# Moving the first feed-forward work of three token blocks to other steps of the attention's tail

## What was changed

On each engine, calls are moved to another n, and nothing else is changed. Unit 0: `x_normal` 11 to 13 and `x_magnitude` 15 to 16 (ACT), `x_start` 13 to 14 and `x_round` 16 to 17 (DVE), `x_T` 17 to 18 (PE) and 18 to 19 (ACT). Unit 2: `first_product` 28 to 31 (PE), `x_normal` 38 to 39 and `x_magnitude` 40 to 41 (ACT), `x_start` 39 to 40 and `x_round` 41 to 42 (DVE). Unit 1 keeps its places.

```diff
--- before.py
+++ after.py
@@ -2239,14 +2239,14 @@
                     first_product(0)
                 if n == 12:
                     first_product(1)
-                if n == 17:
+                if n == 18:
                     x_T(0)
                 if 19 <= n < 27:
                     gate_or_up(0, n - 19)
-                if n == 28:
-                    first_product(2)
                 if n == 30:
                     x_T(1)
+                if n == 31:
+                    first_product(2)
                 if 32 <= n < 40:
                     gate_or_up(1, n - 32)
             turn(1, opened=True)
@@ -2289,11 +2289,11 @@
                 for n in fills(z):
                     fill_and_magnitude(n)
                 n = z - tail
-                if n == 11:
+                if n == 13:
                     x_normal(0)
-                if n == 15:
+                if n == 16:
                     x_magnitude(0)
-                if n == 18:
+                if n == 19:
                     x_T(0)
                 if 20 <= n < 28:
                     leave(0, n - 20, plain=True)
@@ -2309,9 +2309,9 @@
                     h_magnitude(0)
                 if 33 <= n < 41:
                     leave(1, n - 33, plain=True)
-                if n == 38:
+                if n == 39:
                     x_normal(2)
-                if n == 40:
+                if n == 41:
                     x_magnitude(2)
             gate(1)
             hidden_T(0, 0)
@@ -2369,15 +2369,13 @@
                     variances_a(0)
                 if n == 11:
                     roots_a(0)
-                if n == 13:
+                if n == 14:
                     x_start(0)
-                if n == 14:
                     variances_b(0)
                     first_sum(1)
                     first_stats(1)
-                if n == 16:
+                if n == 17:
                     x_round(0)
-                if n == 17:
                     variances_a(1)
                 if n == 20:
                     roots_b(0)
@@ -2401,9 +2399,9 @@
                     h_scaled(0)
                 if n == 38:
                     roots_a(2)
-                if n == 39:
+                if n == 40:
                     x_start(2)
-                if n == 41:
+                if n == 42:
                     x_round(2)
             turn(2, opened=True)
             for i in range(3, fd.turns):
```

## What the kernel has to compute

```python
x = x + tanh(g_xattn[0]) * L0_xattn(layernorm(x), ctx)    # 16 heads, softmax, the 52 keys of least column sum pruned
x = x + tanh(g_ffn[0])   * L0_ffn(layernorm(x))           # fp4 blocks: wdn(silu(gate) * up), 256 -> 704 -> 256
x = x + tanh(g_xattn[1]) * L1_xattn(ctx, layernorm(x))    # linear attention, then a layer norm
x = x + tanh(g_ffn[1])   * L1_ffn(layernorm(x))           # int8 rounding per token and per channel
```

## Where the time went without the edit

| | |
|---|---|
| time, median of 3 runs | 1216.34 us (1213.14 to 1218.12) |
| the profiled execution | 1213.14 us, span 1211.1 us |
| PE busy | 997.9 us, 82% |
| DVE busy | 1013.7 us, 84% |
| ACT busy | 935.9 us, 77% |
| POOL busy | 163.6 us, 14% |
| mean granted TensorE clock | 0.98 |

### One profiled run, no edit

How to read it: one execution, slowest core, us unless ns; L and a number is a source line. 1 busy time by engine, 2 the same in 40 slices (tenths; PEclk the granted TensorE clock), 3 DMA queues, 4 the chain that set the end, 5 groups by cost and what they waited for, 6 DMA issues and landing times.

```text
span 1211.1 us, 17973 instructions
## 1 busy us (share of the span) xinstructions
PE 997.9 (82%) x5672; PEld 476.7 (39%) x5672; DVE 1013.7 (84%) x2009; ACT 935.9 (77%) x2135; POOL 163.6 (14%) x183
## 2 busy tenths in 40 slices
PE   7888999967777677777777778998999999999974
PEld 5554556511111111111111111335677777767652
DVE  6887677788889888889888887567999999999965
ACT  5456565489999999999999998776567667766744
POOL 2221231020000000000000000101232222222212
PEclk9999999989999999999999999989999999999985
DMA  9730653042211222111223101101111211110001
GB/s 308 180 114 1 200 149 104 19 123 38 39 27 34 45 45 45 33 31 29 44 46 80 33 20 35 37 9 40 53 36 36 62 44 36 49 48 27 18 18 35
DMA packets 77906, 71.80 MB, mean 59 GB/s; under 512 B 13754, under 2 KB 71412, under 8 KB 77812
## 3 DMA queue, kind: packets, MB, share of 16 engines
q1 hardware_dynamic: 77812, 70.65, 22.2%
HBM read 42.83 MB, written 27.28 MB: 58 GB/s over the span
## 4 chain that ended last, share of the span: by engine, by line
PE 42%; ACT 39%; issue 9%; DVE 9%; DMA 0%; POOL 0%; ACTq 0%; DVEq 0%
ACT ea L1322 19%; ACT prob L1336 15%; PE ps_a L1598 13%; PE ps_b L1556 8%; PE ps_v L1556 3%; DVE nmax L1223 2%; PE ps_c L1571 2%; PE ps_a L1607 2%; PE ps_c L1632 1%; PE ps_v L1195 1%; PE ps_b L760 1%; PE ps_v L735 1%; PE ps_b L701 1%; PE ps_b L1146 1%; PE ps_c L1179 1%
## 5 line engine op out<-in xcount | busy, mean ns | idle before, releaser
L1322 ACT ACTIVATE ea<-ps_a,nmax 128x512 f32<-128x512 f32 x512 | 362.7, 748 | 72.2 <-DVE nmax L1223 72.2
L1223 DVE TENSOR_REDUCE nmax<-ps_a 128x2 f32<-128x1024 f32 x256 | 313.7, 1225 | 52.7 <-PE ps_a L1146 51.4
L1336 ACT ACTIVATE prob<-ps_b 128x1024 f32<-128x1024 f32 x214 | 236.1, 1103 | 0.0
L1146 PE MATMUL ps_b<-q_st,k_st 52*128 52x512 f16 x512 | 105.8, 391 | 137.7 <-ACT prob L1336 129.6
L1146 PEld LDWEIGHTS ps_b<-q_st,k_st 52*128 52x128 f16 x512 | 26.1, 93 | 364.2 <-ACT prob L1336 303.9
L1598 PE MATMUL ps_a<-wgu,xT 128*128 128x352 f32 x512 | 166.2, 465 | 3.4 <-ACT xT L1761 2.1
L1195 PE MATMUL ps_v<-prob,v_in 128*16 128x512 f32 x1024 | 135.5, 600 | 11.9 <-DVE att L1290 11.5
L1179 PE MATMUL ps_c<-ea,rz 128*32 128x512 f32 x1024 | 137.2, 608 | 0.0
L1322 ACT ACTIVATION_READ_ACCUMULATOR ea<-ps_a,nmax 128x1 f32 x512 | 135.8, 265 | 0.0
L1598 PEld LDWEIGHTS ps_a<-wgu,xT 128*128 128x128 f32 x512 | 92.9, 191 | 48.9 <-issue 7.0
L1773 ACT ACTIVATE ea<-ps_a 128x352 f32<-128x352 f32 x128 | 59.7, 467 | 59.1 <-PE ps_a L1598 58.7
(11 more groups left out here) (279 smaller groups left out, 1685.8 us busy)
## 6 DMA issues: line engine op xcount, KB each, us to landing
k_scr<-k_p SPq DMA_DIRECT2D x24, 256.0 KB, 2.9
q_scr<-q_p SPq DMA_DIRECT2D x24, 256.0 KB, 2.8
q_st<-q_scr SPq DMA_DIRECT2D x32, 192.0 KB, 4.8
k_st<-k_scr SPq DMA_DIRECT2D x32, 192.0 KB, 5.0
c_in<-in_ctx SPq DMA_DIRECT2D x8, 512.0 KB, 4.4
x_in<-in_x SPq DMA_DIRECT2D x8, 512.0 KB, 5.9
v_scr<-v_s SPq DMA_DIRECT2D x8, 512.0 KB, 3.1
v_in<-v_scr SPq DMA_DIRECT2D x16, 256.0 KB, 3.2
```

Source lines behind the costliest of these rows:

```text
L1146: return e.matmul(bank, left[b][o:o + rows, r, t * P:t * P + P], right[b][o:o + rows, r], start=True, stop=True)
L1223: e.tensor_reduce(nmax[u % 2][:, t].rearrange("p (h r) -> p r h", h=2)[:, r], ps_a[:, z % 2 * 2:z % 2 * 2 + 2], AX_X, ALU.max, negate=True ...
L1322: e.activation(ea[c % RING][:, g % 4], ps_a[:, g % 4], ACT.Exp, bias=nmax[u % 2][:, t, n:n + 1], accum_out=tot[u % 2][:, t, n:n + 1]).then ...
L1336: e.activation(dst, ps_b[:, :, :], ACT.Exp).then_inc(s_prob, 1)
```

## A guess before measuring

PE and ACT by turns were taken to set the end, then PE alone once gate and up products run. Waits 2.8 + 1.9 + 0.1 = +4.8 us, with up to 2.9 us of clock weighed a third: likeliest 1221.5 us, range 1216.0 to 1227.0.

## Measured

Slower: a run takes 0.74% more time than it did.

| | before | after |
|---|---|---|
| time, median | 1215.50 us (6 runs, 1212.77 to 1218.12) | 1223.43 us (6 runs, 1222.61 to 1225.43) |
| ratio after/before | | 1.0074, 95% interval 1.0063 to 1.0084 |
| span of the profiled execution | 1211.1 us | 1221.3 us |
| PE busy | 997.9 us | 1004.8 us |
| DVE busy | 1013.7 us | 1014.0 us |

The kernel became slower, by 0.74% by the ratio, which is about 9 us; the medians in the table lie 7.9 us apart, the spans of the two profiled executions 10.2 us. DVE and ACT do the same work in the same time; PE's busy time grew by 6.9 us though it runs the same 5672 matmuls, which is the first sign of its clock.

The account below looks back on a forecast made before the run.

Parts of the forecast that it names:

- the forecast side: Whole kernel: likeliest case 1221.5 us, slower than before; slower by over 0.5% had chance 0.43, faster 0.04.
- the half per cent that had been given the best chance: Whole kernel: time within 0.5% of before, chance 0.53.
- The likeliest case, 1221.5 us: Whole kernel: waits of +4.8 us, plus a possible clock loss of up to 2.9 us weighed with a third.
- The later xn reaches TensorE through VectorE: Unit 0, DVE: x_start to xg runs without a real gap, 8.06 us, keeps its length; xg comes 3.9 us later.
- The first gate product starts 2.8 us later, by the waits alone: Unit 0, PE: first gate product starts near 771.6 instead of 768.8, as ACT's copy also waits for step 19's exponentials.
- The stall ahead of the transposes: Unit 0, PE: it reaches x_T(0) well before xg and stalls some 2.5 us.
- Nothing gives the delay back: Unit 0, from the first gate product: PE is full, so the +2.8 us stays.
- The product of unit 2 leaves a shadow and enters a full stretch, +1.9 us: Unit 2, PE: product leaves the shadow of ACT's SiLU for n = 31, where PE is busy 22.00 of 22 us.
- Unit 2's layer norm and rounding lie beside slack, +0.1 us: Unit 2's moves other than the product: they lie beside slack and come to about +0.1 us.
- The clock: up to 2.9 us more, weighed with a third: Unit 0's new stall, about as long as the 2.32 us idle before a 0.87 clock, may cost 22 x 0.13 us.
- the sum of waits: Units 0 and 2: 2.8 + 1.9 + 0.1 = +4.8 us, before any clock loss.
- The other side: DVE ranks early, xg only about 1 us later, clock back earlier ahead of 793.78, saving up to 2.9 us: 1216 us.

## Looking back

### Why the prediction held, and where it was short

The main cause of the slowdown is the layer norm of unit 0 on ScalarE, put two steps later, behind further exponentials: everything behind it in a chain over VectorE and TensorE starts 4.05 us later, and TensorE, idle more often on the way, falls to 1.2 GHz on top. All six moves of unit 0 together make 6.03 us up to the scores of step 30, of the 8.80 us that the region grew up to the transposes of unit 2. The layer norm is the largest part of it. With that one line moved and nothing else the kernel lost 5.35 us at step 30 and 5.51 at unit 2 (ratio 1.0045, interval 1.0029 to 1.0061); with that one line put back in the changed kernel 3.76 and 4.34 us came back, and the ratio fell from 1.0074 to 1.0044.

The time came out in the stated range and on the forecast side, but beyond the half per cent that had been given the best chance. The waits were forecast well, the clock was not. The likeliest case, 1221.5 us, is no sum of the stated terms either: 1216.34 + 4.8 is 1221.1, and with a third of 2.9 us for the clock 1222.1.

- *The later xn reaches TensorE through VectorE, since its stretch from x_start to xg has no slack.* Right, with its size: 3.9 us were forecast, 4.05 measured. That stretch kept its length: 8.06 us before and 8.18 after (762.30 to 770.48). VectorE waited 3.19 us for xn.
- *The first gate product starts 2.8 us later, by the waits alone.* Right. It started 3.69 us later in the changed kernel, with the transposes and scores ahead of it at half clock; with TensorE's idle time filled with harmless transposes, so that its clock stayed at 1.00, it started 3.02 us later and step 30 3.03. The stall ahead of the transposes, forecast at 2.5 us, was 1.34 us there, behind work at half clock; in the filled kernel, at full clock, 1.97 us of fillers and 0.55 us of idle time stood in its place.
- *Nothing gives the delay back.* Right: with the idle time filled the delay was 3.02 us at the first gate product and 3.03 at step 30, and in the changed kernel the rest of the span behind unit 2's transposes took 380.7 us as before.
- *The product of unit 2 leaves a shadow and enters a full stretch, +1.9 us.* Right: moved alone it cost 2.01 us up to unit 2's transposes (ratio 1.0022).
- *Unit 2's layer norm and rounding lie beside slack, +0.1 us.* Right for the waits: the down product began 0.05 us later with these moves alone. Wrong for the whole: its 24 matmuls then took 7.62 us instead of 5.93, and unit 2's transposes came 1.74 us later, which the sum had no term for. That this belongs to these moves is not shown: with unit 0's layer norm put back in the changed kernel they stayed as they were, and the down product took 5.93 us.
- *The clock: up to 2.9 us more, weighed with a third.* This is the term that was mis-sized, and its trigger was wrong too: the clock was to fall by the new stall at the transposes of unit 0, and it was down ahead of that stall, behind idle times of 1.07 and 0.74 us. The two kernels that differ only in the filled idle time stand 3.92 us apart at the transposes of unit 2 (92.13 and 88.21 us from the first product): 3.00 us around unit 0, the rest further on. By the marks nearly half of the 8.8 us is clock. What is left, 4.88 us, is 3.03 around unit 0 and 1.85 behind it, where the sum of waits had 2.8 and 2.0. These are marks of one execution each, and that of the filled kernel was the slowest of ten; the timed runs give the fillers more: the median fell from 1223.43 to 1218.30 us, the ratio from 1.0074 to 1.0015. So the clock's share may be larger and that of the waits smaller than the marks say. The clock was taken as a chance for one place, and came in two.
- *The other side: xg only about 1 us later, and the clock back earlier behind the longer idle time.* The first half did not happen, xg came 4.05 us later. The second happened in a way: with unit 0's moves alone the clock came back sooner in unit 1's stretch and that stretch was 1.38 us shorter than before. With the product moved alone nothing of the kind was gained.

The Trainium skill, in "TensorE: Matmul & The Clock Gate", section "What's actually happening", says that the throttled state is the default and that activity releases it, and that the moment of the change varies by 500 ns either way, because the monitor runs free of the kernel. The traces agree with the first part: the same instructions took 2.71 us or 1.45 us, with only transposes of no use put in front of them. They also show that the moment varies: the changed kernel and the kernel with unit 0's moves alone run the same instructions up to the eight products behind the first gate product, which took 1.91 and 1.53 us, and the next gate product started 0.61 us apart. By an estimate from this (a stretch at half clock costs half its length) the clock rose 1.2 us apart, a little more than the page's figure spans. That the monitor runs free is shown by no run here.

What stays open is which idle time tips the clock, also at the down product: behind the same wait of 2.04 us it took 7.62 us with unit 2's moves alone, and 5.93 with unit 0's layer norm put back in the changed kernel. In the changed kernel it was already low at the products with the values ahead of x_T(0), when no single idle time of TensorE since the first product of unit 0 had been longer than 1.07 us; before, in the same steps, the longest was 0.75 and the clock stayed. The fillers were put into all these gaps together, and which of them was needed was not tried.

### What to carry to other kernels

When work of the next stage is threaded into a stream that two engines share by turns, follow the moved producer through every in-order stream behind it: the consumer's place does not help, since an engine waits wherever the consumer stands, and all that it had to do behind it waits too. Put independent work where the engine would idle anyway (the first product of unit 2 cost nothing behind the SiLU and 2.0 us three steps later). And when the sum of waits is done, look at what the new waits leave of TensorE's activity: a row of short gaps can cost nearly as much again in clock (3.92 us beside 4.88 here), and harmless transposes in the gaps gave that back here and told the two apart.

### What was not expected of the hardware

- The granted clock fell to 0.5 without any long idle time: gaps of 1.07 and 0.74 us within a few microseconds were the last before it, and TensorE was busy 11.39 of the 14 us from 750 to 764 us. In the same 14 us of the kernel before (748.63 to 762.63), behind which the clock stayed up, it was busy 11.97. The two rows by stretch (busy us of PE, PEld, DVE, ACT, POOL, then granted clock, DMA share, GB/s), after and before:

```profile
750.00:764.00 14.00, 11.39 (x65) 3.46 (x67) 9.21 (x26) 10.28 (x20) 2.29 (x2) 1.00 0.17 48
...
748.63:762.63 14.00, 11.97 (x69) 3.46 (x67) 12.26 (x35) 10.86 (x21) 3.30 (x3) 1.00 0.24 69
```

- Marks do not add where the clock moves: unit 0's moves, the product and unit 2's other moves cost 4.05, 2.01 and 1.74 us alone, 7.80 together, and 8.80 in one kernel, and the layer norm's move alone cost 5.51 us, more than the six moves that hold it. Each is one execution, and in each the clock fell or rose elsewhere. The ratios of the timed runs do add, within their intervals: 0.33, 0.22 and 0.22% alone, 0.74% in one kernel.
